# Query and self-attention key projections: from padded matmuls to compact matmuls and transfers

**Profile.** How to read it: one execution, slowest core, us unless ns; L and a number is a source line. 1 busy time by engine, 2 the same in 40 slices (tenths; PEclk the granted TensorE clock), 3 DMA queues, 4 the chain that set the end, 5 groups by cost and what they waited for, 6 DMA issues and landing times.

```text
span 5572.3 us, 101447 instructions
## 1 busy us (share of the span) xinstructions
PE 5006.0 (90%) x41312; PEld 2776.4 (50%) x41312; DVE 3499.5 (63%) x6335; ACT 2777.4 (50%) x5505; POOL 639.8 (11%) x660
## 2 busy tenths in 40 slices
PE   5888888888888888888899999999999999999999
PEld 2454445555444455554455445544455445554456
DVE  4656666556666655666556666666666666666764
ACT  1455555565555555655454444444444444444444
POOL 1111111101111111111100101010110101010100
PEclk7799999999999999998899999999999999999999
DMA  2112112221211222222222222222222223222221
GB/s 58 33 44 52 39 45 53 52 57 44 52 39 45 53 54 55 46 58 58 62 68 69 61 71 70 67 75 64 68 78 63 74 61 76 72 67 61 72 48 63
DMA packets 167977, 326.96 MB, mean 59 GB/s; under 512 B 25657, under 2 KB 76625, under 8 KB 167521
## 3 DMA queue, kind: packets, MB, share of 16 engines
q1 hardware_dynamic: 167520, 320.49, 23.3%
HBM read 237.40 MB, written 4.19 MB: 43 GB/s over the span
## 4 chain that ended last, share of the span: by engine, by line
PE 44%; DVE 4%; ACT 1%; POOL 1%; issue 1%; DVEq 0%
PE sums L695 8%; PE a L657 8%; PE d L771 5%; PE a L665 5%; PE a L759 5%; PE d L679 4%; DVE d L810 2%; PE d L733 1%; PE d L580 1%; PE a L607 1%; PE d L727 1%; PE d L600 1%; PE a L640 1%; PE d L613 1%; DVE q_sum L786 1%
## 5 line engine op out<-in xcount | busy, mean ns | idle before, releaser
L966 ACT ACTIVATE probs_c<-a 128x512 f32<-128x512 f32 (+1 forms) x3584 | 1833.0, 563 | 2219.1 <-PE a L665 2216.6
L803 DVE TENSOR_REDUCE chunk_max<-d 128x2 f32<-128x808 f32 x1024 | 1005.5, 998 | 563.0 <-PE d L679 558.2
L810 DVE CUSTOM_DVE_ANT_0 d<-d,mcross_q 128x808 f32<-128x808 f32 x1024 | 1023.2, 1012 | 499.4 <-PE d L679 496.8
L695 PE MATMUL sums<-probs_c,vc 128*32 128x256 f32 x13312 | 1113.0, 408 | 13.0 <-PEq L1233 12.9
L665 PE MATMUL a<-qc,kc 25*128 25x256 f32 (+1 forms) x6656 | 926.9, 339 | 185.4 <-ACT probs_c L966 148.8
L679 PE MATMUL d<-kc,qc 24*128 24x404 f32 x4096 | 1066.6, 429 | 26.6 <-DVE vc L871 9.1
L665 PEld LDWEIGHTS a<-qc,kc 25*128 25x128 f32 (+1 forms) x6656 | 544.8, 186 | 873.8 <-issue 409.4
L771 PE MATMUL d<-w_back,hidden 128*128 128x128 f32 x4352 | 598.3, 295 | 35.4 <-DVE chunk_max L810 26.7
L771 PEld LDWEIGHTS d<-w_back,hidden 128*128 128x128 f32 x4352 | 550.2, 205 | 93.4 <-DVE chunk_max L810 36.3
L657 PE MATMUL a<-mcross_k,ident_b 128*128 128x512 bf16 (+1 forms) x1792 | 548.4, 378 | 14.8 <-ACT probs_c L966 14.8
L759 PE MATMUL a<-xT_e,w_in 128*128 128x256 f32 x2176 | 534.5, 390 | 19.7 <-ACT hidden L985 19.7
(11 more groups left out here) (157 smaller groups left out, 4497.8 us busy)
## 6 DMA issues: line engine op xcount, KB each, us to landing
w_in<-in_experts SPq DMA_DIRECT2D x272, 256.0 KB, 2.8
w_back<-in_experts SPq DMA_DIRECT2D x272, 256.0 KB, 3.0
kc<-k_hi SPq DMA_DIRECT2D x1024, 50.0 KB
ctxT<-in_ctxT SPq DMA_DIRECT2D x32, 800.5 KB, 5.1
kc<-k_lo SPq DMA_DIRECT2D x512, 50.0 KB
mask_words<-in_mcross SPq DMA_DIRECT2D x32, 800.5 KB
mask_words<-in_mcrossT SPq DMA_DIRECT2D x32, 768.0 KB
out_x<-xe SPq DMA_DIRECT2D x32, 128.0 KB, 1.8
```

Of the source, the lines that this page charges most:

```text
L695: last = pe.matmul(acc[HP * j:HP * j + HP, :], T["vc"][x.p][0:x.kn, v0:v0 + HP], probs_of(T, x)[0:x.kn, j, half:half + S], start=x.j == 0, ...
L803: done = dve.tensor_reduce(T["chunk_max"][:, x.g % 2, x.i, x.j:x.j + 2, x.c], tile[:].rearrange("p (h n) -> p h n", h=2)[:, :, 0:CHUNK], A ...
L810: done = dve.tensor_tensor_reduce(both, both, mask, 1.0, -3e38, ALU.add, ALU.max, T["chunk_max"][:, x.g % 2, x.i, x.j, x.c:x.c + 1])
L966: act.activation(probs_of(T, x)[0:x.kn, x.j, 0:n], tile[0:x.kn, 0:n], ACT.Exp, scale=SCALE).then_inc(M["a_read"], 1)
```

**Old kernel.**

| | before |
|---|---|
| time, median of 3 runs | 5714.2 us (5595.14 to 5727.63) |
| profiled execution, its own time | 5573.62 us |
| its span | 5572.3 us |
| TensorE matmul busy (PE) | 5006.0 us, 90% |
| TensorE weight load busy (PEld) | 2776.4 us, 50% |
| VectorE busy (DVE) | 3499.5 us, 63% |
| ScalarE busy (ACT) | 2777.4 us, 50% |
| GpSimd busy (POOL) | 639.8 us, 11% |
| mean granted TensorE clock | 0.941 of full speed |

**Reference program.**

```python
def _attn(q_in, k_in, v_in, wq, bq, wk, bk, wv, bv, wo, bo, causal):
    Q = (q_in @ wq + bq).reshape(Bq, Sq, H, HD)
    Kp = (k_in @ wk + bk).reshape(Bq, Sk, H, HD)
    V = (v_in @ wv + bv).reshape(Bq, Sk, H, HD)
    scores = jnp.einsum('bqhd,bkhd->bhqk', Q, Kp) / jnp.sqrt(jnp.float32(HD))
    if causal:
        scores = jnp.where(mask, scores, -jnp.inf)
    a = jax.nn.softmax(scores, axis=-1)
    o = jnp.einsum('bhqk,bkhd->bqhd', a, V).reshape(Bq, Sq, Dm)
    return o @ wo + bo

x = _layernorm(x + _attn(x, x, x, ..., True), ln1_g, ln1_b)
x = _layernorm(x + _attn(x, encoder_output, encoder_output, ..., False), ln2_g, ln2_b)
x = _layernorm(x + _moe(x, router_w, router_b, e_w1, e_b1, e_w2, e_b2), ln3_g, ln3_b)
```

**Patch.** Each projection is one matmul into 256 columns, with its 128 rows in the compact order of heads. VectorE makes its high part in `q_hi` and the low part in `q_lo`. SyncE then lays 8 rows of 256 values at a time into `qs`, `ks` or `qc`: 4 heads x 3 parts x 4 groups = 48 transfers, and for the two queries one more, which clears the row of the maxima. The next projection's split waits until the transfers of the one before have landed. COST and LATER of the step change with it.

```diff
-COST = {"SC": 0.2, "WV": 0.42, "MC": 0.1, "MS": 0.8, "SS": 0.35, "WS": 0.85, "QP": 1.75, "KC": 1.6, "VC": 1.4,
+COST = {"SC": 0.2, "WV": 0.42, "MC": 0.1, "MS": 0.8, "SS": 0.35, "WS": 0.85, "QP": 0.45, "KC": 1.6, "VC": 1.4,
         "EF": 0.87, "ES": 1.8, "OT": 0.9, "OPT": 0.45, "OPM": 0.3, "XT": 0.45, "EBT": 0.3, "EBM": 0.3, "RT": 0.2,
         "NC": 0.45, "NS": 0.45, "SV": 0.5}
-LATER = {"XT": 1.5, "RM1": 1.5, "LN1": 1.5, "RM2": 3.5, "LN2": 4.0, "OT": 2.0, "OPT": 1.5, "OPM": 1.0, "RT": 3.0,
+LATER = {"QP": 3.0, "XT": 1.5, "RM1": 1.5, "LN1": 1.5, "RM2": 3.5, "LN2": 4.0, "OT": 2.0, "OPT": 1.5, "OPM": 1.0, "RT": 3.0,
          "R2": 3.0, "R3": 3.0, "EBT": 1.5, "EBM": 1.0, "NS": 1.5, "ML": 8.0}
...
         if x.kind == "KD":
             x.c = moved[x.g] = moved.get(x.g, 0) + 1
+        elif x.kind == "QP":
+            x.c = made[x.i] = made.get(x.i, 0) + 1
+            x.of["prior"], query = query, x
...
 MOVES = HG * 3
+QMOVES = (NG * HG * 3 + 1, NG * HG * 3, NG * HG * 3 + 1)
...
         elif x.kind == "QP":
             source = T["xT_c" if x.i == 2 else "xT_s"]
             pe.wait_ge(M["a_read"], in_ring(x.of["xc" if x.i == 2 else "xs"]))
-            for g in range(NG):
-                last = pe.matmul(tile[:, g * S:(g + 1) * S], T["w_pad"][:, x.l, x.i, g, :], source[:], start=True,
-                                 stop=True)
-            last.then_inc(M["d_made"], 1)
+            pe.matmul(tile[:, 0:S], T["w_query"][:, x.l, x.i, :], source[:], start=True,
+                      stop=True).then_inc(M["d_made"], 1)
         elif x.kind == "SV":
...
                 if y.g == 0 and y.j == 2:
-                    pe.wait_ge(M["q_made"], nth(y.of["qs"]))
-                    pe.wait_ge(M["q_made"], nth(y.of["ks"]))
+                    pe.wait_ge(M["q_moved", 0], 16 * QMOVES[0] * y.of["qs"].c)
+                    pe.wait_ge(M["q_moved", 1], 16 * QMOVES[1] * y.of["ks"].c)
...
                     if "q" in y.of:
-                        pe.wait_ge(M["q_made"], nth(y.of["q"]))
+                        pe.wait_ge(M["q_moved", 2], 16 * QMOVES[2] * y.of["q"].c)
                     if "moved" in y.of:
                         pe.wait_ge(M["kc_moved", y.g], 16 * MOVES * y.of["moved"].c)
...
         if x.kind == "QP":
-            if x.n >= 1:
-                dve.wait_ge(M["q_made"], x.n)
-            dve.tensor_tensor(T["q_sum"][:], tile[:].rearrange("p (g s) -> p g s", g=NG),
-                              T["b_pad"][:, x.l, x.i, :].unsqueeze(2).to_broadcast([P, NG, S]),
-                              ALU.add).then_inc(M["d_read"], 1)
+            bias = T["b_query"][:, x.l, x.i:x.i + 1]
+            if "prior" in x.of:
+                dve.wait_ge(M["q_moved", x.of["prior"].i], 16 * QMOVES[x.of["prior"].i] * x.of["prior"].c)
+            dve.tensor_scalar(T["q_hi"][:], tile[:, 0:S], bias, None, ALU.add).then_inc(M["q_high"], 1)
+            dve.wait_ge(M["q_high"], nth(x))
+            dve.scalar_tensor_tensor(out=T["q_lo"][:], in0=tile[:, 0:S], scalar=bias, in1=T["q_hi"][:].bitcast(F32),
+                                     op0=ALU.add, op1=ALU.subtract).then_inc(M["d_read"], 1)
         elif x.kind == "SV":
...
     for x in order:
-        if x.kind == "QP":
-            dest = T["qs"] if x.i == 0 else T["ks"] if x.i == 1 else T["qc"][x.p]
-            pool.wait_ge(M["d_read"], in_ring(x))
-            pool.tensor_scalar(T["q_high"][:], T["q_sum"][:], T["low_rows"][:, int(x.i == 1):int(x.i == 1) + 1], 1.0,
-                               ALU.mult, ALU.mult).then_inc(M["qx_split"], 1)
-            pool.wait_ge(M["qx_split"], nth(x))
-            pool.tensor_tensor(dest[:], T["q_sum"][:], T["q_high"][:].bitcast(F32),
-                               ALU.subtract).then_inc(M["q_made"], 1)
-        elif x.kind == "RS":
+        if x.kind == "RS":
             value, row = (T["x_in"], 0) if x.role == "s" else (T["mid"][x.p], 1)
...
+        elif x.kind == "QP":
+            sp.wait_ge(M["d_read"], in_ring(x))
+            dest = T["qs"] if x.i == 0 else T["ks"] if x.i == 1 else T["qc"][x.p]
+            for j in range(HG):
+                for part, source in enumerate((T["q_hi"], T["q_lo"] if x.i == 1 else T["q_hi"],
+                                               T["q_hi"] if x.i == 1 else T["q_lo"])):
+                    for g in range(NG):
+                        head = g * GR + j * HD
+                        rows = slice(HP * j + part * HD, HP * j + (part + 1) * HD)
+                        sp.dma_start(dest[rows, g, :].bitcast(F32), source[head:head + HD, :].bitcast(F32)
+                                     ).then_inc(M["q_moved", x.i], 16)
+            if x.i != 1:
+                sp.dma_start(dest[MROW:P:HP, :, :].bitcast(F32), T["none"][0:HG, :, :]).then_inc(M["q_moved", x.i], 16)
         elif x.kind == "KD":
...
-        "w_pad": sb("w_pad", [P, 2, 3, NG, P]), "b_pad": sb("b_pad", [P, 2, 3, NG]),
-        "low_rows": sb("low_rows", [P, 2]), "w_key": sb("w_key", [P, 2, D]), "w_val": sb("w_val", [P, 2, 2, VCOLS]),
+        "w_query": sb("w_query", [P, 2, 3, D]), "b_query": sb("b_query", [P, 2, 3]),
+        "w_key": sb("w_key", [P, 2, D]), "w_val": sb("w_val", [P, 2, 2, VCOLS]),
         "w_out": sb("w_out", [P, 2, 2, D]), "b_k": sb("b_k", [P, 2]), "b_val": sb("b_val", [P, 2, 2, VCOLS]),
...
-        "q_sum": sb("q_sum", [P, NG, S]), "q_high": sb("q_high", [P, NG, S], F32R),
+        "q_hi": sb("q_hi", [P, S], F32R), "q_lo": sb("q_lo", [P, S], F32R), "none": sb("none", [HG, NG, S]),
...
-    dve.memset(T["q_sum"][:], 1.0)
+    for tile in (T["qs"], T["ks"], *T["qc"]):
+        dve.memset(tile[:].bitcast(F32), 0.0)
...
+    for g in range(NG):
+        sp.dma_start(T["ks"][MROW:P:HP, g, :].bitcast(F32), T["k_hi"][0:HG, 0:S].bitcast(F32)).then_inc(placed, 16)
```

More of the change, by code:

```diff
@@ L440, in numbered @@
     slots = {"d": 2, "a": 3}
-    moved, loaded, groups, tanhs = {}, {}, 0, 0
+    moved, loaded, made, query, groups, tanhs = {}, {}, {}, None, 0, 0
     place = {id(x): i for i, x in enumerate(order)}
@@ L493, in round_of @@
     return flat(weave((0, 1, plan.attention(t)), *side))
-NAMES = ("d_made", "d_read", "a_made", "a_read", "sums_made", "sums_read", "qx_split", "q_made", "maxima_made",
+NAMES = ("d_made", "d_read", "a_made", "a_read", "sums_made", "sums_read", "q_high", "maxima_made",
          "ln_step", "ln_var", "ln_root", "ln_scaled", "scaled", "rm_var", "rm_root", "rm_done", "rt_step", "rt_read", "rt_first",
@@ L1089, in sync_program @@
                          ).then_inc(M["stored"], 16)
+    for i in range(3):
+        moved = [x for x in order if x.kind == "QP" and x.i == i]
+        sp.wait_ge(M["q_moved", i], 16 * QMOVES[i] * len(moved))
     for g in range(NG):
@@ L1174, in program @@
     M = {name: ctx.enter_context(nc.semaphore(name)) for name in NAMES + ("stored",)}
+    for i in range(3):
+        M["q_moved", i] = ctx.enter_context(nc.semaphore(f"q_moved{i}"))
     for g in range(NG):
@@ L1188, in program @@
         sp.dma_start(T["probs_c"][n][:, 0:QT, 0:S], t[name]).then_inc(set_up, 16)
+    b_groups = T["tmp_e"][:, 0, 0:2 * 3 * NG].rearrange("p (l n g) -> p l n g", l=2, n=3)
+    for g in range(NG):
+        sp.dma_start(b_groups[g * GR:(g + 1) * GR], t["b_q"][0:GR]).then_inc(set_up, 16)
     for l in range(2):
         sp.dma_start(w_split[l], t["w_split"][:, l]).then_inc(set_up, 16)
-    for tile in (T["b_pad"], T["low_rows"], T["w_pad"], T["nm_s"], T["nm_c"]):
+    for tile in (T["none"], T["nm_s"], T["nm_c"]):
         dve.memset(tile[:], 0.0)
@@ L1195, in program @@
         dve.memset(values[:, (KT - 1) * VCOLS:], 0.0)
-    dve.memset(T["q_sum"][:], 1.0)
+    for tile in (T["qs"], T["ks"], *T["qc"]):
+        dve.memset(tile[:].bitcast(F32), 0.0)
     dve.memset(T["k_hi"][:].bitcast(F32), 1.0).then_inc(cleared, 1)
     dve.wait_ge(cleared, 1)
-    dve.wait_ge(set_up, 16 * (len(loads) + 4))
+    dve.wait_ge(set_up, 16 * (len(loads) + NG + 4))
     dve.tensor_copy(T["causal_q"][:], T["probs_c"][0][:, 0:QT, 0:S])
@@ L1202, in program @@
     dve.tensor_copy(T["ident_b"][:], T["ident"][:])
[L1203 to L1207, removed]
+    for g in range(NG):
+        dve.tensor_copy(T["b_query"][g * GR:(g + 1) * GR], b_groups[g * GR:(g + 1) * GR, :, :, g])
+    for l, n in ((0, 0), (0, 1), (0, 2), (1, 0), (1, 1), (1, 2)):
+        copied = dve.tensor_copy(T["w_query"][:, l, n].rearrange("p (g r) -> p g r", g=NG), w_split[l][:, n, :, 0:GR])
     copied.then_inc(cleared, 1)
```

**Predicted.** TensorE, busy 90% of the span, was taken to bound the kernel. 5,572 + 2,400 of waits - 109 of matmuls = 7,860 us; with a little for clock and longer timed runs, 7,950 us was predicted, 8 chances in 10 between 7,300 and 8,550.

**Effect.** The kernel now needs 46.3% more time.

The kernel takes 8222.51 us (median of 10 runs, 8197.45 to 8253.55). The kernel before takes 5688.94 us (median of 10, 5595.14 to 5735.89). The ratio is 1.463, with a 95% interval of 1.455 to 1.470: slower by 46%. The ratios here compare the fast runs alone, those within 1.5% of the fastest of their kernel; of the kernel before these are two here (5595.14 and 5648.81 us), and the medians of all runs give 1.445.

What follows compares the result with a forecast made beforehand.

Steps and rivals of the forecast that it cites:

- The issue time of a transfer: SyncE's queue: an issue over 8 partitions takes 0.63 us whatever its bytes, 0.04 us between two; 32 us for one projection's 48.
- Landing: End of each projection's transfers: about 2 us more to land after the 32 us of issuing.
- First stop: VectorE may not split the keys before the query's transfers land; it and TensorE stand still some 28 us an item.
- Second stop: The first self-attention maxima wait for the keys' transfers; they were 7 us behind the keys: 27 us an item.
- Third stop: The next item's cross maxima wait for the cross query; by plan some 15 us behind: 20 us an item.
- Together 75 us an item: Sum of the three waits on the path in each item: 2,400 us for 32 items.
- The lower clock: TensorE at a lower clock after the stops may add a little; no separate size was given.
- The matmuls saved: TensorE: nine of each item's twelve projection matmuls dropped, 9 x 0.38 us x 32 items = 109 us less.
- The strongest way to end not slower: 1 KB-row issues cost a small fraction of 0.63 us, or waits hide: about 5,560 us; within 2%: 0.03, faster: 0.02.

**Why the prediction was right.**

The kernel was forecast at 7,950 us, from 7,300 to 8,550, and took 8,223 us. The main cause is the time that SyncE needs to issue 146 transfers for each item in one queue, 0.62 us each (there are 32 items, 16 in each of two layers): with one transfer left of each projection and all else as in the change the kernel took 5,559 us, and with the same bytes in a quarter of the transfers 6,015 us. With a sixteenth of the bytes in the same transfers it stayed at 8,197 us.

The cost of an issue and the path held; two of the three stops, the clock and the count of matmuls did not come out as priced.

- **The issue time of a transfer, 0.63 us and 0.04 between two, taken from transfers of other sizes.** Right. The median issue was 0.624 to 0.625 us, and 49 of them took 32.6 us. It was the same for rows of 64 bytes, 1 KB and 4 KB.
- **Landing, about 2 us.** Right: VectorE went on 1.7 us after the last issue of the query had ended.
- **First stop, VectorE before the keys' split, 28 us an item.** VectorE's wait was 978.5 / 32 = 30.6 us. TensorE felt it as waits for VectorE of 454.9 + 451.2 + 29.4 us, 29.2 us an item.
- **Second stop, TensorE before the self-attention maxima, 27 us an item.** 742.6 / 32 = 23.2 us. TensorE came to this point some 11 us behind the keys' split (3142.66 us to 3177.37 - 23.53 = 3153.84 us in the round looked at), not 7 us.
- **Third stop, TensorE before the next item's cross maxima, 20 us an item.** 387.4 us for 16 items and, by the same line and number, 358.8 us for the others, so 23.3 us an item. TensorE came to this point 11 us behind the split, not 15 (3262.43 us to 3297.79 - 23.87 = 3273.92 us in the round looked at). The profile does not name what ended the second sum; one of its stops ended 1.8 us behind the last issue for the cross query, and with one transfer left they are gone.
- **Together 75 us an item, 2,400 us.** 29.2 + 23.2 + 23.3 = 75.7 us, 2,424 us. Against the kernel with one transfer for each projection, TensorE's idle time grew by 2,366 us. That the three errors nearly cancel is chance.
- **The lower clock "may add a little"; the number forecast left 90 us for it and for the longer timed runs.** This is the term that was mis-sized. All matmuls but those of the projections were busy for 5191.9 us, against 4775.5 us in the profiled execution before: 416 us more. In the kernel with one transfer left they took 4896.0 us, so 296 us of the 416 come with the transfers. Right behind a stop of 24 us TensorE worked 9 us at a granted clock of 0.50, the level of 1.2 GHz; the mean of the run fell to 0.776. The Trainium skill (TensorE: Matmul & The Clock Gate, section What's actually happening) gives 1.2 GHz for an idle or cold array; the granted clock of 0.50 behind the stop agrees. The other 121 us are there without the transfers, at a mean clock of 0.924 against 0.941. The kernel before was itself granted 0.904 to 0.942 in 13 runs, so its profiled execution, from which the forecast started, was one of the quickest. What decides the clock of such a run was not tested.
- **The matmuls saved, 9 x 0.38 us x 32 = 109 us.** The count was half of what it should be, and the time came out near it by luck. Each matmul of a projection is two instructions in the trace (four matmuls are eight, below), and 0.38 us is the time of one of them. The projections' busy time fell from 161.9 + 68.6 us to 49.8 + 21.9 us in the kernel with one transfer for each, 159 us less. What that is worth shows at the same granted clock: at 0.925 that kernel took 5545.23 and 5546.67 us, and the kernel before 5645.06 us, about 100 us more. Its profiled span is only 5572.3 - 5551.3 = 21 us shorter, and its ratio to before is 0.993 (0.989 to 0.997), as the other matmuls' 121 us at the lower clock and 17 us more of idle time stand against the 159.
- **The strongest way to end not slower, cheap issues for 1 KB rows or waits hidden by other work.** Neither happened. A second pair of buffers, which lets VectorE run ahead, brought 1.0%, and TensorE idled as long as without it (2,957 against 2,950 us): the wait moved from VectorE's split to TensorE's maxima.

The four matmuls of one projection in the kernel before, from TensorE's timeline:

```profile
2221.30 1.99 PE L580 MATMUL d<-xT_s,w_pad 128*128 128x256 f32 x8 [1.70 <-DVE k_lo L862]
```

The profiled execution after adds up from the one before in the terms of the forecast, in us: 5572.3 + 2383.4 of idle time of TensorE (forecast 2,400) - 156.1 of the projections' matmuls (109) + 416.4 of all other matmuls (90, with the timed runs) = 8216.0. The forecast was 273 us (3%) under the measured median, and the lower clock alone is some 330 us of error; the other two terms took 64 us off it.

**What to carry to other kernels.**

Price a laying-out by transfers by their number first: count the issues, multiply by the issue time of a like transfer in the trace (here 0.62 us over 8 partitions), and compare the product with the gap between producer and consumer in the fixed order. Here a sixteenth of the bytes in the same transfers changed nothing, and a quarter of the transfers took 2,208 us off. A second buffer does not shorten a serial chain of issues: TensorE idled as long as before. A second queue does, at the price of the engine that issues: with half of the transfers issued by ScalarE the kernel took 7245.13 us, 12% less, and TensorE waited 909.8 us for ScalarE's probabilities in place of 135.4. A stop of TensorE costs more than its length: price the matmuls behind it at the lower clock (296 us here, beside 2,366 us of stops). And count a matmul's instructions in the trace before multiplying by the time of one.

**What the runs showed of the hardware that was not expected.**

- Two queues that issue at once, as where ScalarE issued half of the transfers, slow each other a little: 0.624 us for SyncE alone, 0.703 (SyncE) and 0.717 us (ScalarE) as medians of the query's transfers side by side.
- Issue time depends on the transfer, but not on its bytes: 256 KB from HBM into 128 partitions took 0.33 us (the median for the expert weights before), 8 KB within SBUF between sets of 8 partitions 0.62 us, and 4 KB a partition from 4 partitions within SBUF (the clearing of the row of the maxima) 0.53 us. Which difference decides was not tested.
- A VectorE pass of 256 columns took 0.46 us on 32 partitions and 0.48 us on 128: with the groups made side by side in 32 partitions there are four times as many passes, at nearly the same price each.
